# A selective scan with one of four input products on GpSimd, and attention masks issued in the projection stage

## The edit

In the scan two states make a pair. For the second state of a pair GpSimd makes the input product of half 1 (`x_row`) in SBUF, from dt*u and a row of B that a DMA spreads (`b_row`); ScalarE writes that scan's decay to the PSUM banks of half 1. The rows of B are stored to DRAM with those of C. The skip term u*D is added by TensorE with a diagonal matrix, the gate with silu(z) is applied by VectorE in the scan stage when a sequence's sum is complete, and the output stage reads the gated values in place. The loops of the scan stage are unrolled. The mask rows of attention are loaded by SyncE's queue at the beginning of the projection stage instead of ScalarE's at the beginning of attention, and that stage issues 25 row loads instead of 30.

```diff
@@ -227,7 +227,7 @@
-    g.c_rows = nc.dram_tensor("c_rows_dram", [16, N], F32).ap()
+    g.bc_rows = nc.dram_tensor("bc_rows_dram", [32, N], F32).ap()
...
@@ -238,7 +238,7 @@
 ROWS_A_CHUNK = 5
-ROWS_BEGUN = ROWS_A_CHUNK * (NCH - CPB)
+ROWS_BEGUN = ROWS_A_CHUNK * (NCH - CPB - 1)
...
@@ -274,6 +274,13 @@
         def _(sp):
             for k in range(2):
                 sp.sem_inc(written[k], WRITES)
+            for r in range(2):
+
+                at = HROWS * r + ROWS_QK
+                sp.dma_start(g.kr[at:at + 3 + PPB, :, :, :].rearrange("r s p t -> r (s p) t"),
+                             g.w["page_k"].rearrange("r (a t) -> r a t", a=1).to_broadcast([3 + PPB, RING * GP, T])).then_inc(g.masks_in, 16)
+                sp.dma_start(g.qr[at + 3:at + 3 + PPB, :, :, :].rearrange("r s p t -> r (s p) t"),
+                             g.w["page_q"].rearrange("r (a t) -> r a t", a=1).to_broadcast([PPB, RING * GP, T])).then_inc(g.masks_in, 16)
             begun = 0
...
@@ -632,13 +639,6 @@
         def _(act):
-            for r in range(2):
-
-                at = HROWS * r + ROWS_QK
-                act.dma_start(kr[at:at + 3 + PPB, :, :, :].rearrange("r s p t -> r (s p) t"),
-                              g.w["page_k"].rearrange("r (a t) -> r a t", a=1).to_broadcast([3 + PPB, RING * GP, T])).then_inc(masks_in, 16)
-                act.dma_start(qr[at + 3:at + 3 + PPB, :, :, :].rearrange("r s p t -> r (s p) t"),
-                              g.w["page_q"].rearrange("r (a t) -> r a t", a=1).to_broadcast([PPB, RING * GP, T])).then_inc(masks_in, 16)
             act.preload_act_table(ACT.Exp)
...
             pe.wait_ge(g.consts_loaded, 32)
-            pe.wait_ge(masks_in, 64)
+            pe.wait_ge(g.masks_in, 64)
             def maxima(m):
@@ -1175,6 +1175,7 @@
     with ExitStack() as ctx:
         g.V = ctx.enter_context(nc.sbuf_tensor("V", [P, B * 4, T // P, 32], F32))
         g.qr, g.kr = (ctx.enter_context(nc.sbuf_tensor(n, [P, RING, GP, T], BF16)) for n in ("qr", "kr"))
+        g.masks_in = ctx.enter_context(nc.semaphore("masks_in"))
         g.rows_in = [ctx.enter_context(nc.semaphore(f"rows_in{r}")) for r in range(RING)]
         project_qkv(nc, g, q)
         attend(nc, g)
...
                     sp.wait_ge(whole_ready, c + 1)
-                    sp.dma_start(g.c_rows[:, tokens(c)], bc_whole[NS:2 * NS, k, :]).then_inc(c_written[k], 16)
+                    sp.dma_start(g.bc_rows[:, tokens(c)], bc_whole[:, k, :]).then_inc(c_written[k], 16)
             for k in range(2):
                 sp.wait_ge(c_written[k], 16 + 16 * B)
@@ -1444,23 +1445,22 @@
         sem = lambda name: ctx.enter_context(nc.semaphore(f"ms_{name}"))
         PS = g.PS
         h = g.xnT[:, :].rearrange("p (k d t) -> p k d t", k=2, d=DI)
-        dtu, decay = sb("dtu", [P, DI, T]), sb("decay", [P, 2, DI, T])
+        dtu, decay = sb("dtu", [P, DI, T]), sb("decay", [P, 3, T])
+        b_row, x_row = sb("b_row", [P, T]), sb("x_row", [P, T])
         c_rows, ch = sb("c_rows", [P, C_RING, T]), sb("ch", [P, DI, T])
-        b_spread, decay_ready, dtu_ready, h_input, scanned, ch_ready, summed, u_ready = map(sem, (
-            "b_spread", "decay_ready", "dtu_ready", "h_input", "scanned", "ch_ready", "summed", "u_ready"))
+        diag = sb("diag", [P, DI, P])
+        b_spread, decay_ready, late_decay_ready, dtu_ready, input_ready, x_row_ready, scanned, ch_ready, summed, gated, diag_ready, b_in = map(sem, (
+            "b_spread", "decay_ready", "late_decay_ready", "dtu_ready", "input_ready", "x_row_ready", "scanned", "ch_ready", "summed", "gated",
+            "diag_ready", "b_in"))
         c_in = [sem(f"c_in{r}") for r in range(C_RING)]
         block = ctx.enter_context(nc.Block())
         X_BANK, Y_BANK = 0, 4
...
+        JB = NS // 2
+        PAIRS_ALL = B * JB
+        SKIP_AT = JB // 2
         def sequence(b):
-            return bass.ds(b * T, T)
+            return slice(b * T, (b + 1) * T)
         def inputs(half):
@@ -1469,122 +1469,167 @@
         def sums(half):
             return PS[:, Y_BANK + 2 * half:Y_BANK + 2 * half + 2, :].rearrange("p k t -> p (k t)")
+        def scans(p, odd, half):
+            return 4 * p + 2 * odd + half + 1
+        def early(p, odd, half):
+            return 3 * p + 2 * odd + half + 1
         @block.sync
         def _(sp):
...
+            def c_row(p, odd):
+                s = 2 * p + odd
+                if p >= C_RING // 2:
+                    sp.wait_ge(ch_ready, scans(p - C_RING // 2, odd, 1))
+                sp.dma_start(c_rows[:, s % C_RING, :], g.bc_rows[NS + s % NS:NS + s % NS + 1, sequence(s // NS)].to_broadcast([P, T])).then_inc(c_in[s % C_RING], 16)
+            for p in range(PAIRS_ALL):
+                n, b = 2 * p % NS + 1, p // JB
+                if p > 0:
+                    sp.wait_ge(x_row_ready, p)
+                sp.dma_start(b_row[:, :], g.bc_rows[n:n + 1, sequence(b)].to_broadcast([P, T])).then_inc(b_in, 16)
+                c_row(p, 0)
+                c_row(p, 1)
         @block.tensor
         def _(pe):
...
+            def spread(p, odd, half):
+                n, b = 2 * p % NS + odd, p // JB
+                if odd:
+                    pe.wait_ge(scanned, scans(p, 0, half))
+                elif p > 0:
+                    pe.wait_ge(scanned, scans(p - 1, 1, half))
                 for q in range(CPB):
-                    last = pe.matmul(PS[:, X_BANK + 2 * half + q, :], m.sel_b[:, n, :] if isinstance(n, int) else m.sel_b[:, bass.ds(n, 1), :],
-                                     m.bc[:, bass.ds(b * T + q * CH, CH)], start=True, stop=True)
+                    last = pe.matmul(PS[:, X_BANK + 2 * half + q, :], m.sel_b[:, n, :], m.bc[:, b * T + q * CH:b * T + (q + 1) * CH], start=True, stop=True)
                 last.then_inc(b_spread, 1)
-            def add(s, half, first=False, final=False):
-                pe.wait_ge(ch_ready, C_RING * DI + DI * s + half + 1)
+            def add(p, odd, half):
+                b, j = divmod(p, JB)
+                if j == 0 and not odd and b > 0:
+                    pe.wait_ge(gated, DI * (b - 1) + half + 1)
+                pe.wait_ge(ch_ready, scans(p, odd, half))
                 for q in range(CPB):
-                    last = pe.matmul(PS[:, Y_BANK + 2 * half + q, :], g.ident[:, :], ch[:, half, q * CH:(q + 1) * CH], start=first, stop=final)
+                    last = pe.matmul(PS[:, Y_BANK + 2 * half + q, :], g.ident[:, :], ch[:, half, q * CH:(q + 1) * CH],
+                                     start=j == 0 and not odd, stop=j == JB - 1 and bool(odd))
                 last.then_inc(summed, 1)
...
+            def skip(b, half):
+                for q in range(CPB):
+                    pe.matmul(PS[:, Y_BANK + 2 * half + q, :], diag[:, half, :], m.u[:, half, b * T + q * CH:b * T + (q + 1) * CH], start=False, stop=False)
+            pe.wait_ge(diag_ready, DI)
+            spread(0, 0, 0)
+            spread(0, 0, 1)
+            for p in range(PAIRS_ALL):
+                spread(p, 1, 0)
+                add(p, 0, 0)
+                if p + 1 < PAIRS_ALL:
+                    spread(p + 1, 0, 0)
+                add(p, 0, 1)
+                if p + 1 < PAIRS_ALL:
+                    spread(p + 1, 0, 1)
+                add(p, 1, 0)
+                if p % JB == SKIP_AT:
+                    skip(p // JB, 0)
+                if p % JB == SKIP_AT + 1:
+                    skip(p // JB, 1)
+                add(p, 1, 1)
         @block.scalar
         def _(act):
             act.preload_act_table(ACT.Exp)
...
+            for p in range(PAIRS_ALL):
+                n, b = 2 * p % NS, p // JB
+                for odd, half in ((0, 0), (0, 1), (1, 0)):
+                    if p > 0:
+                        act.wait_ge(scanned, scans(p - 1, odd, half))
+                    act.activation(decay[:, 2 * odd + half, :], m.dt[:, half, sequence(b)], ACT.Exp, scale=m.a[:, half, n + odd:n + odd + 1]).then_inc(decay_ready, 1)
+                act.wait_ge(scanned, scans(p, 0, 1))
+                act.activation(inputs(1), m.dt[:, 1, sequence(b)], ACT.Exp, scale=m.a[:, 1, n + 1:n + 2]).then_inc(late_decay_ready, 1)
         @block.vector
         def _(dve):
...
+            def times_u(b, half):
+                if b > 0:
+                    dve.wait_ge(input_ready, early(JB * b - 1, 1 - half, half))
+                if b > 0 and half == 1:
+                    dve.wait_ge(x_row_ready, JB * b)
+                dve.tensor_tensor(dtu[:, half, :], m.dt[:, half, sequence(b)], m.u[:, half, sequence(b)], ALU.mult).then_inc(dtu_ready, 1)
+            def scan_input(p, odd, half):
+                dve.wait_ge(dtu_ready, DI * (p // JB) + half + 1)
+                dve.wait_ge(b_spread, early(p, odd, half))
+                dve.tensor_tensor(inputs(half), dtu[:, half, :], inputs(half), ALU.mult).then_inc(input_ready, 1)
+            def scan(p, odd, half):
+                if p > 0:
```

(129 more changed lines are left out.)

## What the kernel has to compute

```python
# L0: attention, 16 heads of 8, keys of later pages of 32 tokens masked out
q = apply_rope((x @ wq).reshape(B, T, H, D)); lat = x @ w_down
k = apply_rope((lat @ wk_up).reshape(B, T, H, D)); v = (lat @ wv_up).reshape(B, T, H, D)
scores = einsum('bqhd,bkhd->bhqk', q, k) / sqrt(D)
scores = where(pages[None, :] <= pages[:, None], scores, -max)
out = einsum('bhqk,bkhd->bqhd', softmax(scores), v).reshape(B, T, E) @ wo

# L1: selective scan, 256 inner channels, 16 states
dt = softplus(dt_low @ dt_proj_w.T + dt_proj_b)      # (B, T, 256)
A = -exp(A_log)                                      # (256, 16)
def step(h, t):
    dA = exp(dt_t[..., None] * A)
    h = dA * h + (dt_t * u_t)[..., None] * B_t[:, None, :]
    return h, einsum('bdn,bn->bd', h, C_t)
y = scan(step) + u * D
y = y * silu(z)
out = y @ out_proj_w.T @ fc2_w.T + fc2_b
```

## Where the time went without the edit

| measure | value |
|---|---|
| time, median of 3 runs | 1579.98 us (1579.91 to 1580.32) |
| time of the profiled execution | 1579.82 us |
| its span | 1578.0 us |
| VectorE (DVE) busy | 1171.5 us, 74% |
| TensorE matmuls (PE) busy | 1248.7 us, 79% |
| ScalarE (ACT) busy | 727.4 us, 46% |
| GpSimd (POOL) busy | 506.3 us, 32% |

### Profiler output for the unedited kernel

How to read it: one execution, slowest core, us unless ns; L and a number is a source line. 1 busy time by engine, 2 the same in 40 slices (tenths; PEclk the granted TensorE clock), 3 DMA queues, 4 the chain that set the end, 5 groups by cost and what they waited for, 6 DMA issues and landing times. The chain is left out here.

```text
span 1578.0 us, 23831 instructions
## 1 busy us (share of the span) xinstructions
PE 1248.7 (79%) x7728; PEld 585.0 (37%) x7728; DVE 1171.5 (74%) x1342; ACT 727.4 (46%) x1121; POOL 506.3 (32%) x371
## 2 busy tenths in 40 slices
PE   4917999999985679999978767667666766666998
PEld 2402333333333534444533212222222222246565
DVE  5838999999954534444456789999999999984444
ACT  2504999999994143333336763323323323302221
POOL 2310001011002212233242256667666766622000
PEclk9956999999997579999988869999999999995999
DMA  3321111111104200000010022212212212100000
GB/s 89 137 74 36 64 45 54 51 56 57 37 21 118 68 0 1 0 0 0 0 27 0 4 69 80 79 58 76 80 66 76 70 66 80 53 1 27 14 13 27
DMA packets 45554, 74.01 MB, mean 47 GB/s; under 512 B 8983, under 2 KB 24999, under 8 KB 45479
## 3 DMA queue, kind: packets, MB, share of 16 engines
q1 hardware_dynamic: 44776, 72.26, 14.1%
q10 hardware_dynamic: 702, 0.73, 0.2%
HBM read 59.47 MB, written 13.11 MB: 46 GB/s over the span
## 5 line engine op out<-in xcount | busy, mean ns | idle before, releaser
L1586 POOL TENSOR_TENSOR ms_ch<-xnT,ms_c_rows 128x1024 f32<-128x1024 f32 x128 | 307.8, 2406 | 156.9 <-DVE xnT L1555 130.1
L611 DVE TENSOR_REDUCE att_found<-PS 128x2 f32<-128x1024 f32 (+2 forms) x288 | 333.4, 1219 | 19.9 <-PE PS L690 17.9
L666 ACT ACTIVATE att_prob<-PS 128x512 f32<-128x512 f32 x576 | 313.4, 596 | 28.3 <-PE PS L712 15.3
L1555 DVE TENSOR_TENSOR_SCAN xnT<-ms_decay,PS 128x1024 f32<-128x1024 f32 x128 | 285.2, 2269 | 0.0
L1533 ACT ACTIVATE ms_decay<-m_dt,m_a 128x1024 f32 x128 | 146.7, 1148 | 300.2 <-DVE xnT L1555 300.2
L1495 PE MATMUL PS<-ms_ch,ident_sb 128*128 128x512 f32 x512 | 265.3, 644 | 5.9 <-DVE m_u L1561 3.3
L1488 PE MATMUL PS<-m_bc,m_w_sel_b 96*128 96x512 bf16 (+1 forms) x256 | 83.9, 413 | 149.7 <-DVE xnT L1555 142.5
L731 PE MATMUL PS<-att_prob,att_v 128*32 128x256 f32 (+1 forms) x2560 | 182.2, 371 | 3.0 <-ACT att_out L655 2.8
L1550 DVE TENSOR_TENSOR PS<-ms_dtu,PS 128x1024 f32<-128x1024 f32 x128 | 150.9, 1215 | 16.0 <-PE PS L1488 15.6
L690 PE MATMUL PS<-kr,qr 55*128 55x128 bf16 (+4 forms) x1152 | 121.0, 291 | 41.4 <-DMA qr<-page_q 27.6
L1495 PEld LDWEIGHTS PS<-ms_ch,ident_sb 128*128 128x128 f32 x512 | 105.2, 207 | 101.8 <-issue 78.0
(11 more groups left out here) (209 smaller groups left out, 1594.1 us busy)
## 6 DMA issues: line engine op xcount, KB each, us to landing
ms_c_rows<-c_rows_dram SPq DMA_DIRECT2D x64, 512.0 KB, 3.6
qk_parts_dram<-qkv_parts SPq DMA_DIRECT2D x48, 128.0 KB, 1.8
heads_dram<-att_out SPq DMA_DIRECT2D x16, 256.0 KB, 2.5
qr<-qk_parts_dram SPq DMA_DIRECT2D x32, 96.0 KB
qr<-qk_parts_dram SPq DMA_DIRECT2D x96, 32.0 KB
kr<-qk_parts_dram SPq DMA_DIRECT2D x96, 32.0 KB
kr<-qk_parts_dram SPq DMA_DIRECT2D x32, 96.0 KB
X<-x SPq DMA_DIRECT2D x4, 512.0 KB, 6.0
```

The lines of the kernel that those rows point to most:

```text
L611: dve.tensor_reduce(found[:, :, pair, first:first + (n - 1) * step + 1:step], PS[:, bank:bank + 2, :].rearrange("p r (w n) -> p r w n", w= ...
L666: act.activation(prob[:, step % PROB_RING * GH + h, :], PS[:, SCORE_BANK + unit % SCORE_RING, :], ACT.Exp, scale=float(D) ** -0.5).then_in ...
L1555: dve.tensor_tensor_scan(h[:, k, half, :], decay[:, k, half, :], inputs(half), 0.0, ALU.mult, ALU.add).then_inc(scanned, 1)
L1586: pool.tensor_tensor(ch[:, half, :], h[:, r % 2, half, :], c_rows[:, r, :], ALU.mult).then_inc(ch_ready, 1)
```

## Expected

VectorE was taken to bound the scan stage, its products and scans running back to back. Terms of 36 - 3 + 8 + 4 + 11 = 56 us saved gave 1,524 us, range 1,512 to 1,545 us.

## Measured

Faster: a run takes 3.4% less time than it did.

The changed kernel takes 1527.28 us (median of 4 runs, 1524.85 to 1529.38), the kernel before 1580.15 us in the same session. The ratio is 0.9663, 95% interval 0.9646 to 0.968: 52.9 us less. The spans of the two profiled executions are 1578.0 and 1527.6 us, 50.4 us apart; the changed kernel's profiled execution took 1529.38 us and was the longest of its four.

What follows compares the result with a forecast made beforehand.

Steps and rivals of the forecast that it cites:

- VectorE bounds the scan, and a product fewer shortens each pair of states: Scan stage: VectorE's pair falls from 13.24 to 12.1 us with one product given to GpSimd; 32 pairs save 36 us.
- The direct succession of product and scan costs 0.1 us a pair: Scan stage: one scan now directly follows the product it reads, estimated at 0.1 us a pair, 3 us lost.
- 8 us of waits come back, as the loops are unrolled and the skip term moves: Scan stage: about 8 us back of the waits on TensorE's spread and of those between sequences.
- GpSimd is nearly full but not ahead of VectorE: Scan stage: GpSimd's five products take 12.0 us a pair against VectorE's 12.1 us; the extra product arrives in time.
- Attention starts 11 us earlier: Start of attention: masks issued in the projection give 9.5 us, five row loads fewer about 2 us; 11 us counted.
- The output stage gains 4 us: Output stage: loses products of 1.28 us in eight chunks, at most 10 us; TensorE then paces, so 4 us counted.
- The feared disturbance between GpSimd and VectorE: Scan stage: both engines, nearly always busy, disturb each other; 2.4 us more a pair, about 1,605 us; chance of slower 0.04.

## Review

### Why the prediction was right

The forecast was 1,524 us (1,512 to 1,545); measured are 1527.28 us. The main cause is the product taken off VectorE. In the scan stage two states make a pair, with four input products and four scans; the change gives one of the four products to GpSimd. With this offload alone undone (all four products of a pair on VectorE, unrolled loops, skip term, gate and masks as in the change) the kernel's ratio to the kernel before was 0.9869 instead of 0.9663, which is 32.5 us more, and the scan stage took 464.5 instead of 432.1 us. Point by point:

- **VectorE bounds the scan, and a product fewer shortens each pair of states: right.** The pair went from 13.24 to 12.34 us, 28.8 us over 32 pairs.
- **The direct succession of product and scan costs 0.1 us a pair: the step that was mis-sized.** The forecast's 0.1 us came from no row. The scan starts 1.34 us after its product's start instead of 1.12 us, so 0.22 us, 7 us in all instead of 3. The product's 36 us less this 7 us are the 28.8 us.
- **8 us of waits come back, as the loops are unrolled and the skip term moves: right in size, in part by another way.** 36.2 - 28.8 = 7.4 us of the scan stage lie outside the steady pair. In them VectorE's wait for TensorE's spread (the copying of a row of B to all partitions of PSUM) fell from 15.6 to 12.1 us only, and its waits for the last sums of a sequence from 7.3 to 4.0 us. But with the offload undone and the loops unrolled the wait for the spread was 15.3 us, and the whole stage only 3.8 us shorter than before the change. So unrolling did not shorten that wait; it fell with the offload, and why is open. With GpSimd's extra product cut to 64 columns it was 4.2 us. TensorE runs its additions and spreads in order, so a late GpSimd product can hold a spread, and so can its own clock (0.50 of full, 1.2 GHz, in the stretch ahead of such a wait); how much belongs to each isn't settled.
- **GpSimd is nearly full but not ahead of VectorE: right for the steady pair.** GpSimd was idle for 0.66 us of it, and its products took 2,378 ns after 2,406 ns. With its extra product nearly gone the kernel took 6 us less (the scan stage 9.8 us less in the trace), so in single places it does come too late.
- **Attention starts 11 us earlier: right.** 11.7 us at its first matmul, 11.1 us where the scan starts. With the masks alone put back the kernel took 9.3 us more and the first matmul came 8.3 us later; the remaining 3.3 us are the five row loads fewer at the end of the projection, for which 2 us were forecast, and the masks 9.5 us.
- **The output stage gains 4 us: 2.1 us in this trace, 3.7 us at full clock.** The products were gone, but the first addition came 4.95 us after the last gate, and the second one 2.5 us after the first, as TensorE's matmuls paced the stage; the granted clock was 0.62 from 1352 to 1355 us and 0.92 over the stage. In the traces of two other kernels with the same output stage (all products on VectorE, and the extra product on VectorE ahead of the third) the clock was 1.00 throughout: the same 132 matmuls were busy for 15.24 instead of 16.87 us and the stage took 19.1 instead of 20.7 us; before the change it took 22.8 us, at 1.00 too.
- **The feared disturbance between GpSimd and VectorE: it did not come in the pairs, and the runs show what keeps it away.** It exists. With ScalarE's decay for the last scan of each pair written to SBUF instead of PSUM, so that this scan read two SBUF operands, the kernel took 34 us more: GpSimd's products rose from 2,378 to 2,717 ns in the mean, and the longest of these scans from 2.28 to 4.43 us. An extra VectorE product with two SBUF inputs took 2.58 us when GpSimd was in a product, ending 1.09 us after it. In the changed kernel each steady VectorE operation of the pair has an operand in PSUM, and its durations stay (1,213 ns, 2,266 and 2,275 ns). Only the dt*u product between two sequences reads two SBUF inputs there, and a GpSimd product beside it took 3.25 instead of 2.35 us. The forecast's strongest way to a slower kernel, put as mutual slowing of two busy engines, was thus off in its mechanism: being busy together lengthened no instruction, two SBUF operands did. The Trainium skill's page SBUF — State Buffer, section "SBUF: two separate sides", states an exclusive lock, held for a whole instruction, between GpSimd and a VectorE operation with two SBUF inputs; these runs agree, with 2.58 us against 1.2 us.

The forecast of 56 us was 3 us above the measured 52.9 us. Against the stages of the two traces its errors are 4 us too few for the gap between product and scan and 2 us too many for the output stage, with under 1 us in the waits and at attention's start; that leaves 49.4 us. The traces' spans differ by 50.4 us and the medians by 52.9 us, as the changed kernel's profiled execution was 2.1 us longer than its median. So part of the closeness is the spread between executions.

### What to carry to other kernels

When one engine's instruction stream bounds a loop, moving one instruction in four to an engine with room is worth that instruction's start-to-start time, less the gap that opens where a reader now directly follows its writer (here 1.12 us less 0.22 us a pair of states). When GpSimd works beside VectorE, give every VectorE operation at least one operand in PSUM; one scan a pair with both operands in SBUF cost 34 us, as much as the whole offload gained. A load that the next stage's first instruction waits for belongs in the stage before (9.3 us here), and bulk loads whose issue delays a stage's end belong behind it (3.3 us for five of them).

### What the runs showed of the hardware that was not expected

- A VectorE product of 128x1024 with two SBUF inputs took 1.46 us (median, where it starts near the end of a GpSimd product) or 2.66 us (median, where it starts inside one); with one input in PSUM 1.21 us beside the same GpSimd products.
- The blocking goes both ways: two GpSimd products took 5.64 instead of 4.75 us around one such VectorE product.
- A scan that reads the result of the VectorE instruction directly ahead starts 0.22 us later than one with another instruction between (1.34 instead of 1.12 us after the start of the instruction ahead).
- The place of one extra product with two SBUF inputs in VectorE's order, ahead of or behind the pair's third product, changed the scan stage from 474.8 to 513.9 us.
- The same 132 matmuls of the output stage were busy for 15.24 us at a granted clock of 1.00 and for 16.87 us at 0.92.
